# Attention of a macaron block: sixteen pairs of heads written out instead of looped, with the exponentials' scale in a register

## The chip, the cores and the metric

The kernel runs on one core of one Trainium2 chip. The metric is the time of one execution on the device in microseconds (us), as the median of repeated runs. The profile shows one execution; its own time stands beside its span below.

## What is computed

Input x has 2 batches of 2048 tokens with 256 features. The block is FFN, attention, FFN, each behind a layer norm and with a residual:

```
x = x + 0.5 * ffn(layernorm(x))
x = x + attention(layernorm(x))
x = x + 0.5 * ffn(layernorm(x))

# attention, 16 heads of 16 features
q, k, v = x @ w_q.T, x @ w_k.T, x @ w_v.T
scores  = (q @ k.T) / sqrt(16), -1e9 above the diagonal
out     = softmax(scores) @ v @ w_o.T + b_o

# ffn: weights are signs (+1 / -1), 512 -> 1024 -> 1024 -> 256
h = 2 * relu(s0 * [x, -x] @ W0);  h = 2 * relu(s1 * h @ W1);  s2 * h @ W2
```

## The kernel before

The program has three phases. Phase A (up to about 480 us) is the first FFN and the q, k, v projections, which go to scratch in HBM. Phase B is attention; it lasts from about 475 to 1300 us, and the change lies in it. Phase C is the output projection and the second FFN.

**Phase B works on 16 "pairs"**, a pair being two heads of one batch (2 batches x 8). A pair has four chunks of 512 queries, and chunk i needs 2i+2 **steps** (causal), so a pair has 20 steps: chunk 0 has steps 0 and 1, chunk 1 steps 2 to 5, chunk 2 steps 6 to 11, chunk 3 steps 12 to 19. A step has 4 slots (two blocks of 128 keys for each of two heads). For each slot:

- TensorE writes the transposed scores into one of three PSUM banks (`scores`, L1191, four matmuls of 32 columns at L1201);
- ScalarE takes the exponential into `probs` (L1161) and frees the bank;
- GpSimd zeroes what lies above the diagonal (L1114), in the diagonal steps alone;
- three steps later (`PV_LAG`) TensorE multiplies with v (`products`, L1206, matmuls at L1222) into `ctx_ps`, which at a chunk's end ScalarE copies to `ctx_out` (L1150) and SyncE stores (L1066).

The softmax's maximum comes from a **max pass**, which runs ahead of the scores. It has 40 "units" a pair (TensorE L568 and L573, VectorE's maximum L588) and 4 "turns", one per chunk: TensorE turns the maxima of a chunk into a row (L577), VectorE copies it to `m_row` (L601), and SyncE writes that row with two small DMAs into rows of the q operand (`sp_rows`, L603 to L608), so that the score matmul subtracts it. The first scores of a chunk wait for these DMAs: `rows_in` at L1197. The turn of chunk 2 stands in the pair's own step 3, that of chunk 3 in step 9; those of chunks 0 and 1 are made in the pair before.

The order is a table. `OWN_POINTS` and `AHEAD_POINTS` (L66, L67) say after which slot (4 x step + slot) of a pair each unit or turn is issued; `PV_POINTS` (L61) says after which slot of a step the product and the copy of a finished chunk are issued. The next pair's q, k and v are loaded into the other buffer by `load_pair` (L297): 16 DMAs for q and k and one for v, issued by SyncE once the last product of the pair before is done. TensorE waits for q and k at the start of step 9 (`load_wait`, L1230).

Two pairs make a **body**. Body 0 and body 7 are straight code, bodies 1 to 6 are a loop on every engine (L1095, L1118, L1136, L1174, L1250); within the loop what the engines wait for is computed in registers. SyncE's order within a pair is written by hand (L1074):

```
order = [turns[0], "load", 0, 1, turns[1]] + turns[2:3] + [2] + turns[3:4] + [3]
```

`turns[0]` is the pair's own turn of chunk 2, "load" the 17 loads, and a number the store of that chunk's context. All these DMAs are issued from the one queue of SyncE, one after the other. The last slot of a body takes bank 1 out of turn (L544).

Of the kernel before, what the change touches and what calls it, by code (L numbers as in the profile page):

```python
# [49 lines left out]
BODY_PAIRS = 2  # L50
BODIES = BATCH * PAIRS // BODY_PAIRS
# [11 lines left out]
TURN_DELAY = (2, 7, 3)  # L63


OWN_POINTS = (1, 2, 3, 8, 9, 12, 13, 15, 15, 16, 19, 21, 22, 25, 27, 28, 29, 31, 33, 34, 39)  # L66
AHEAD_POINTS = (39, 41, 41, 44, 46, 47, 51, 52, 52, 54, 56, 57, 59, 62, 63, 66, 68, 68, 71, 73, 75, 77, 77)  # L67
# [181 lines left out]
def build(nc, x, w_q, w_k, w_v, w_o, b_o, k0, k1, k2, s0, s1, s2, out):  # L249
# [8 lines left out]
    with ExitStack() as top:  # L258
# [239 lines left out]
        def with_turns(lo, hi):  # L498

            seq = []  # L500
            for n in range(lo, hi):
                seq.append(units[n])
                seq += [("turn", i) for i in range(QCH - 1) if last_unit[i] + TURN_DELAY[i] == n]
            return seq

        AHEAD = with_turns(0, LEAD)
        OWN = with_turns(LEAD, UNITS) + [("turn", QCH - 1)]
        assert len(AHEAD) == len(AHEAD_POINTS) and len(OWN) == len(OWN_POINTS)
        assert len(AHEAD) + len(OWN) == S_USES and S_USES % 2 == 0
# [17 lines left out]
        def schedule(u, last):  # L527

            plan = [[] for _ in range(4 * STEPS)]
            work = [(u, x) for x in OWN] + [(1 - u, x) for x in AHEAD]  # L530
            for use, ((buf, x), point) in enumerate(zip(work, OWN_POINTS + AHEAD_POINTS)):
                if buf == u or not last:
                    plan[point].append((buf, x, use))
            return plan

        def diagonal(s):
            return chunk_of[s] * TPC <= step_slots(s)[0][0]

        body_steps = [(u, s) for u in range(BODY_PAIRS) for s in range(STEPS)]
        LOAD_STEP = AHEAD_POINTS[0] // 4  # L540
        OUT_PROJ_STEP = STEPS - 6
        EXPS, NSTEP = 4 * len(body_steps), len(body_steps)

        def bank(k):  # L544

            return 1 if k == EXPS - 1 else k % ST_BANKS

        def bank_free(k):

            return next(n for n in range(k - 1, k - EXPS, -1) if bank(n % EXPS) == bank(k)) + 1  # L550
# [503 lines left out]
        with ExitStack() as st:  # L1054
# [7 lines left out]
            @block.sync  # L1062
            def _(sp):
                def store(pair, n, i):
                    wait(sp, se.ctx_done, n + 1)
                    sp.dma_start(ctx_scr[bass.ds(pair, 1), :, i * CH:(i + 1) * CH].rearrange("o p n -> (o p) n"),  # L1066
                                 ctx_out[:, i % 2, :]).then_inc(ctx_st[i % 2], 16)

                def body(it, last):
                    for u in range(BODY_PAIRS):  # L1070
                        pair = it * BODY_PAIRS + u
                        base = pair * S_USES + len(AHEAD)
                        turns = [(b, x[1], use) for step in schedule(u, last and u == 1) for b, x, use in step if x[0] == "turn"]
                        order = [turns[0], "load", 0, 1, turns[1]] + turns[2:3] + [2] + turns[3:4] + [3]  # L1074
                        for x in order:
                            if x == "load":
                                wait(sp, se.pv_done, pair * STEPS)
                                if last and u == 1:
                                    load_ctx(sp, 0, 0)
                                else:  # L1080
                                    load_pair(sp, 1 - u, pair + 1)
                                continue
                            if last and u == 1 and x == QCH - 2:
                                wait(sp, sc.ctx_n, 1)
                                load_ctx(sp, 0, 1)
                            if isinstance(x, int):
                                store(pair, pair * QCH + x, x)
                            else:
                                sp_rows(sp, x[0], x[1], base + x[2])
# [12 lines left out]
            def _(pool):  # L1102
                def body(it):
                    for g, (u, s) in enumerate(body_steps):
                        if not diagonal(s):
                            continue
                        i = chunk_of[s]
                        for par in range(2):
                            kb, _, c0 = step_slots(s)[2 * par]
                            w = (kb - TPC * i + 1) * P - c0  # L1110
                            pool.wait_ge(se.exp_done, it * EXPS + 4 * g + 2 * par + 2)
                            pool.sem_inc(se.gate_pool, 1)
                            view = probs[:, g % P_SLOTS, 2 * par:2 * par + 2, c0:c0 + w]
                            nc.gpsimd.affine_select(out=view, in_=view, compare_op=ALU.is_ge, fill=0.0,  # L1114
                                                    base=c0 - (kb - TPC * i) * P, pattern=[[0, 2], [1, w]],
                                                    channel_multiplier=-1).then_inc(se.mask_done, 1)

                with pool.Fori(0, BODIES - 1) as it:  # L1118
                    body(it)
                body(BODIES - 1)  # L1120

            @block.vector
            def _(dve):
# [3 lines left out]
                def body(it, last):  # L1127
                    for u in range(BODY_PAIRS):
                        pair = it * BODY_PAIRS + u
                        for step in schedule(u, last and u == 1):  # L1130
                            for buf, x, use in step:
                                i = x[1] if x[0] == "turn" else x[1] // TPC
                                owner = pair if buf == u else pair + 1
                                dve_item(buf, x, pair * S_USES + len(AHEAD) + use, (len(AHEAD) + use) % 2, owner * QCH + i)

                with dve.Fori(0, BODIES - 1) as it:  # L1136
                    body(it, False)
                body(BODIES - 1, True)

            @block.scalar  # L1140
            def _(act):
                ends = [g + PV_LAG for g, (u, s) in enumerate(body_steps) if s + 1 == STEPS or chunk_of[s + 1] != chunk_of[s]]

                def body(it, first=False, last=False):
                    def evacuate(n, body=0):

                        stored = BODY_PAIRS * QCH * 8
                        wait(act, se.pv_done, it * NSTEP + (body * NSTEP + ends[n] - PV_LAG + 1))
                        wait(act, ctx_st[n % 2], it * stored + (body * stored + n // 2 * 16))
                        nc.scalar.activation(ctx_out[:, n % 2, :], ctx_ps[:, :], ACT.Copy).then_inc(se.ctx_done, 1)  # L1150

                    for g, (u, s) in enumerate(body_steps):
                        for j, (kb, h, c0) in enumerate(step_slots(s)):
                            k = 4 * g + j
                            if first and k == 4 * (P_SLOTS - 1):
                                act.wait_ge(sa.qk_st, NCH * 128)
                                act.wait_ge(sa.v_st, NCH * 64)
                            if j == 0:
                                wait(act, se.pv_done, it * NSTEP + (g - P_SLOTS + 1))
                            wait(act, se.st_ready, it * EXPS + k + 1)  # L1160
                            nc.scalar.activation(probs[:, g % P_SLOTS, j, c0:CH], st_ps[bank(k)][:, c0:CH], ACT.Exp,  # L1161
                                                 scale=exp_scale[:, 0:1]).then_inc(se.exp_done, 1)
                            if j == PV_POINTS[s] and g in ends:
                                evacuate(ends.index(g))
                            if j == PV_POINTS[s] and g + NSTEP in ends and not first:
                                evacuate(ends.index(g + NSTEP), -1)
                    if last:
                        act_ln_sqrt(ln3, 0)
                        for n, g in enumerate(ends):
                            if g >= NSTEP:  # L1170
                                evacuate(n)
# [245 lines left out]
```

## Time and profile before

| | us |
|---|---|
| median of 3 runs | 1689.33 |
| lowest, highest | 1683.36, 1690.95 |
| the profiled execution's own time | 1687.42 |
| its span, first to last instruction | 1685.7 |
| TensorE busy in it | 1610.8 (96%) |
| VectorE busy | 1158.1 (69%) |
| ScalarE busy | 948.2 (56%) |
| GpSimd busy | 160.1 (9%) |

The page cuts the span in 40 slices of 42 us; attention is slices 12 to 31. A matmul's start is measured and its end modelled, so TensorE's busy share says little of whether it could have gone faster; for that one looks at when the next group starts. The line L1201 is a score matmul, L1222 a product, L568 and L573 the max pass, L1161 an exponential.

### The profile page before, as it was taken

Reading aid. Unit: us, or ns where it says so; the run is one execution under the profiler, and the core shown is the slowest. Engines: PE = TensorE matmul, PEld = TensorE weight load, DVE = VectorE, ACT = ScalarE, POOL = GpSimd, SP = SyncE. Lnnn points to the kernel's source line nnn. Section 1 sums busy time; section 2 is a strip of 40 time slices with the busy share of each in tenths; the row PEclk is TensorE's granted clock in tenths of the full one; section 3 lists DMA queues with packets and bytes.
Section 4 is the critical chain, followed back from the end, with each engine's and each line's share of the span. In section 5 each row is a group of like instructions: output and inputs, shape, how many; then the busy total and the mean of one; then the engine's idle time right before and its main releaser. Section 6 shows DMA issues by size and latency. Waiting matters only on the chain.

```text
span 1685.7 us, 40071 instructions
## 1 busy us (share of the span) xinstructions
PE 1610.8 (96%) x14224; PEld 731.9 (43%) x14224; DVE 1158.1 (69%) x1746; ACT 948.2 (56%) x1703; POOL 160.1 (9%) x320
## 2 busy tenths in 40 slices
PE   6899999999989999898999999999997899999998
PEld 3455555555533333333333333333332455555554
DVE  6545543454589888787887878878886556666632
ACT  2223223232279999797997989889997222222211
POOL 5200000000011111111111111111110000000000
PEclk9999999999999999999999999999999899999999
DMA  5011013110131112220122202222213111113000
GB/s 172 0 51 50 0 50 87 50 36 14 49 104 50 37 51 65 59 65 26 49 65 59 65 30 51 59 60 63 59 44 102 51 51 50 50 50 110 15 12 13
DMA packets 115790, 89.42 MB, mean 53 GB/s; under 512 B 76080, under 2 KB 95152, under 8 KB 115632
## 3 DMA queue, kind: packets, MB, share of 16 engines
q1 hardware_dynamic: 115632, 87.20, 18.0%
q8 instruction: 113, 1.85, 0.5%
q14 instruction: 45, 0.37, 0.1%
HBM read 49.15 MB, written 37.75 MB: 52 GB/s over the span
## 4 chain that ended last, share of the span: by engine, by line
PE 87%; DVE 3%; issue 3%; ACT 2%; DMA 2%; SPq 2%; DVEq 0%; ACTq 0%
PE ffn_mm L400 26%; PE ffn_mm L1201 16%; PE ffn_mm L1222 13%; PE ffn_mm L388 7%; PE ffn_acc L416 7%; PE ffn_acc L568 5%; PE ffn_tr L568 5%; PE ffn_mm L667 3%; PE ffn_acc L679 2%; ACT probs L1161 2%; PE ffn_acc L488 1%; PE ffn_tr L375 1%; PE ffn_tr L573 1%; DVE qk L1282 1%; DMA qk<-ctx_scr 1%
## 5 line engine op out<-in xcount | busy, mean ns | idle before, releaser
L1161 ACT ACTIVATE probs<-ffn_mm,exp_scale 128x512 f32<-128x512 f32 (+3 forms) x1280 | 705.5, 641 | 96.4 <-PE ffn_mm L1201 90.7
L1201 PE MATMUL ffn_mm<-qk 66*32 66x512 f16 (+7 forms) x5120 | 413.5, 359 | 25.2 <-issue 19.9
L588 DVE TENSOR_REDUCE m_part<-ffn_acc 128x2 f32<-128x1024 f32 (+1 forms) x314 | 351.2, 1119 | 76.4 <-PE ffn_acc L568 44.1
L400 PE MATMUL ffn_mm<-ffn_h1h,w 128*128 128x512 f16 x1024 | 389.4, 380 | 7.5 <-DVE ffn_h2l L453 7.5
L400 PE MATMUL ffn_mm<-ffn_h1l,w 128*128 128x512 f16 x1024 | 389.2, 380 | 0.0
L588 DVE TENSOR_REDUCE m_part<-ffn_tr 128x2 f32<-128x1024 f32 (+3 forms) x326 | 328.0, 1006 | 28.6 <-PE ffn_tr L573 15.4
L1222 PE MATMUL ffn_mm<-probs,v 128*32 128x512 f32 (+3 forms) x2560 | 307.7, 538 | 2.3
L446 ACT ACTIVATE ffn_h2h<-ffn_mm 128x512 f16<-128x512 f32 x128 | 76.2, 598 | 309.2 <-PE ffn_mm L400 294.5
L1201 PEld LDWEIGHTS ffn_mm<-qk 66*32 66x32 f16 (+1 forms) x5120 | 131.5, 94 | 252.3 <-ACT probs L1161 136.0
L453 DVE SCALAR_TENSOR_TENSOR ffn_h2l<-ffn_mm,ffn_h2h 128x512 f16<-128x512 f32 x128 | 86.3, 688 | 188.5 <-ACT ffn_h2h L446 188.5
L1114 POOL TENSOR_SCALAR_AFFINE_SELECT probs<-probs 128x256 f32<-128x256 f32 (+1 forms) x256 | 108.0, 422 | 734.8 <-ACT probs L1161 734.6
L400 PEld LDWEIGHTS ffn_mm<-ffn_h1h,w 128*128 128x128 f16 x1024 | 100.5, 98 | 126.0 <-DVE ffn_h2l L453 8.0
L446 ACT ACTIVATE ffn_h1h<-ffn_mm 128x512 f16<-128x512 f32 x128 | 76.5, 598 | 139.8 <-PE ffn_mm L388 139.8
L400 PEld LDWEIGHTS ffn_mm<-ffn_h1l,w 128*128 128x128 f16 x1024 | 100.5, 98 | 117.9 <-issue 1.3
L568 PE MATMUL ffn_acc<-qk 64*128 64x512 f16 (+1 forms) x628 | 117.3, 370 | 3.6 <-DVE m_part L588 2.8
L568 PE MATMUL ffn_tr<-qk 64*128 64x512 f16 (+3 forms) x652 | 114.5, 346 | 0.5
L416 PE MATMUL ffn_acc<-w,ffn_h2h 128*128 128x256 f16 x512 | 113.8, 273 | 0.3 <-DVE ffn_h2l L453 0.3
L416 PE MATMUL ffn_acc<-w,ffn_h2l 128*128 128x256 f16 x512 | 113.7, 273 | 0.0
L453 DVE SCALAR_TENSOR_TENSOR ffn_h1l<-ffn_mm,ffn_h1h 128x512 f16<-128x512 f32 x128 | 88.6, 692 | 35.6 <-ACT ffn_h1h L446 35.1
L388 PE MATMUL ffn_mm<-ffn_xh,w 128*128 128x512 f16 x256 | 99.3, 388 | 3.5 <-DVE ffn_xl L432 2.4
L388 PE MATMUL ffn_mm<-ffn_xl,w 128*128 128x512 f16 x256 | 99.2, 388 | 0.0
L1222 PEld LDWEIGHTS ffn_mm<-probs,v 128*32 128x32 f32 x2560 | 74.4, 110 | 32.9 <-ACT ctx_out L1150 8.1
(99 smaller groups left out, 1104.9 us busy)
## 6 DMA issues: line engine op xcount, KB each, us to landing
qk<-qk_scr SPq DMA_DIRECT2D x256, 64.0 KB, 2.6
ctx_scr<-ctx_out SPq DMA_DIRECT2D x64, 256.0 KB, 2.8
qk<-ctx_scr SPq DMA_DIRECT2D x64, 256.0 KB
v_scr<-v_pad SPq DMA_DIRECT2D x32, 256.0 KB, 2.9
v<-v_scr SPq DMA_DIRECT2D x16, 512.0 KB, 4.6
x_res<-L_attn_x SPq DMA_DIRECT2D x8, 512.0 KB, 3.8
qk_scr<-qk_hi SPq DMA_DIRECT2D x32, 128.0 KB, 1.8
qk_scr<-qk_lo SPq DMA_DIRECT2D x32, 128.0 KB, 1.8
```

Source lines behind the costliest of these rows:

```text
L388: ins = nc.tensor.matmul(f.mm[:, m % 4, :], w0[:, kt, m * P:(m + 1) * P], part[:, kt, :], start=(kt == 0 and part is f.xh), stop=(kt == DT ...
L400: ins = nc.tensor.matmul(f.mm[:, m % 4, :], w1[:, kt, m * P:(m + 1) * P], part[:, kt, :], start=(kt == 0 and part is f.h1h), stop=(kt == H ...
L416: ins = nc.tensor.matmul(f.acc[:, t // 2, t % 2 * D:(t % 2 + 1) * D], part[:, kt, t * P:(t + 1) * P], w2[:, kt, :], start=(kt == 0 and par ...
L446: nc.scalar.activation(dst[:, m, :], f.mm[:, m % 4, :], ACT.Relu).then_inc(hi, 1)
L453: nc.vector.scalar_tensor_tensor(out=dst[:, m, :], in0=f.mm[:, m % 4, :], scalar=0.0, in1=src[:, m, :], op0=ALU.max, op1=ALU.subtract).the ...
L568: ins = nc.tensor.matmul(s_ps[slot][:, h, 0:w], q_part(u, h, HEAD_ROWS[h], slice(t * P, (t + 1) * P)), k_part(u, h, HEAD_ROWS[h], slice(r ...
L588: nc.vector.tensor_reduce(m_part[u][:, t, :, r], s_ps[slot][:, :, 0:w], AX.X, ALU.max).then_inc(sb.s_done, 1)
L667: ins = nc.tensor.matmul(f.mm[:, j, :], w_t[:, j // DT, kt, j % DT * P:(j % DT + 1) * P], src[:, kt, :], start=(kt == 0), stop=(kt == DT - 1))
L1114: nc.gpsimd.affine_select(out=view, in_=view, compare_op=ALU.is_ge, fill=0.0, base=c0 - (kb - TPC * i) * P, pattern=[[0, 2], [1, w]], chan ...
L1161: nc.scalar.activation(probs[:, g % P_SLOTS, j, c0:CH], st_ps[bank(k)][:, c0:CH], ACT.Exp, scale=exp_scale[:, 0:1]).then_inc(se.exp_done, 1)
L1201: ins = nc.tensor.matmul(st_ps[bank(k)][c:c + 32, c0:CH], k_part(u, h, rows, slice(kb * P + c, kb * P + c + 32)), q_part(u, h, rows, slice ...
L1222: ins = nc.tensor.matmul(ctx_ps[row:row + 32, c0:CH], v_buf[u][:, kb, h * 32:(h + 1) * 32], probs[:, g % P_SLOTS, j, c0:CH], start=start, ...
```

## The change

1. **No loops in phase B.** All 16 pairs are straight code on all five engines, with constants for every wait. The bank goes by `k % 3` throughout.
2. **The scale of the exponential** is read once from `exp_scale` into a register of ScalarE and given to each of the 1280 instructions from there, in place of a 128x1 operand.
3. **The table** becomes `ITEM_POINTS`, with twice the point plus one bit that says whether the item stands behind the product of that slot. Every bit is 1, so the items stand where they stood.
4. **The wait for the next pair's q and k** stands before the first unit that reads them (step 9, last slot) and no longer at the start of step 9.
5. **SyncE's order** is no longer a list. It follows the same walk over steps and slots as the other engines: a turn's DMAs at its item, a store at the slot of the copy, and the loads at step `PV_LAG - 1` at the slot `PV_POINTS` names.

```
-        def bank(k):
-
-            return 1 if k == EXPS - 1 else k % ST_BANKS
+        def bank(k):
+            return k % ST_BANKS
...
-                        order = [turns[0], "load", 0, 1, turns[1]] + turns[2:3] + [2] + turns[3:4] + [3]
...
-                body(0, False)
-                with sp.Fori(1, BODIES - 1) as it:
-                    body(it, False)
-                body(BODIES - 1, True)
+                for pair in range(ALL_PAIRS):
+                    last = pair == ALL_PAIRS - 1
+                    for s in range(STEPS + (PV_LAG if last else 0)):
+                        g = pair * STEPS + s
+                        for j in range(4):
+                            for _, owner, x, use in items(pair, s, j) if s < STEPS else ():
+                                if x[0] == "turn":
+                                    sp_rows(sp, owner % 2, x[1], use)
+                            if j == PV_POINTS[s % STEPS] and g in ends:
+                                n = ends.index(g)
+                                if last and n == len(ends) - 2:
+                                    wait(sp, sc.ctx_n, 1)
+                                    load_ctx(sp, 0, 1)
+                                store(n // QCH, n, n % QCH)
+                            if j == PV_POINTS[s % STEPS] and s == PV_LAG - 1:
+                                wait(sp, se.pv_done, pair * STEPS)
+                                if last:
+                                    load_ctx(sp, 0, 0)
+                                else:
+                                    load_pair(sp, 1 - pair % 2, pair + 1)
...
-                            nc.scalar.activation(probs[:, g % P_SLOTS, j, c0:CH], st_ps[bank(k)][:, c0:CH], ACT.Exp,
-                                                 scale=exp_scale[:, 0:1]).then_inc(se.exp_done, 1)
+                scale_now = act.alloc_register("exp_scale")
+                act.reg_load(scale_now, exp_scale[0:1, 0:1].bitcast(U32))
...
+                        nc.scalar.activation(probs[:, g % P_SLOTS, j, c0:CH], st_ps[bank(k)][:, c0:CH], ACT.Exp,
+                                             scale=scale_now).then_inc(se.exp_done, 1)
...
+                def max_pass(pair, s, j, after):
+                    for late, owner, x, use in items(pair, s, j):
+                        if late != after:
+                            continue
+                        if owner != pair and x == units[0]:
+                            load_wait(owner % 2, owner // 2)
+                        pe_item(owner % 2, x, use % 2, use - 1, owner * QCH + x[1] + 1 if x[0] == "turn" else None)
```

**Where instructions move: SyncE, around step 2 of the second pair** (the pair whose operands are in `qk1`). L1066 is the store of chunk 3 of the pair before, L607 with `m_row` the two DMAs of this pair's turn of chunk 2, and L303 is the first of the 17 loads of the next pair; 14 more of these stand between L304 and the one of v. Before:

```order
L1066 DMA ctx_scr<-ctx_out 128x512 [waits b_ctx_done]
L607 DMA qk1<-m_row 2x4x128 [waits b_s_done]
L607 DMA qk1<-m_row 2x4x128
L303 DMA qk0<-qk_scr 16x2048 [waits b_pv_done]
L304 DMA qk0<-qk_scr 16x2048
...
L305 DMA v0<-v_scr 128x16x64
L1066 DMA ctx_scr<-ctx_out 128x512 [waits b_ctx_done] x2
```

The same place now (the lines are 1 to 2 lower):

```order
L1064 DMA ctx_scr<-ctx_out 128x512 [waits b_ctx_done]
L302 DMA qk0<-qk_scr 16x2048 [waits b_pv_done]
L303 DMA qk0<-qk_scr 16x2048
...
L304 DMA v0<-v_scr 128x16x64
L605 DMA qk1<-m_row 2x4x128 [waits b_s_done]
L605 DMA qk1<-m_row 2x4x128
L1064 DMA ctx_scr<-ctx_out 128x512 [waits b_ctx_done] x2
```

The two DMAs of the turn of chunk 2 stood before the loads and now stand behind all 17 of them. It is so in each of the first 15 pairs; in the last one the 8 DMAs of `load_ctx` stand in the loads' place.

**TensorE at the start of step 9 of the first pair.** L1201 is a score matmul, L1222 a product. Before, with the wait for the next pair's q and k (`b_qk_in1`) on the third row:

```order
L1201 MATMUL ffn_mm<-qk 32x512 [waits b_exp_done]
L1201 MATMUL ffn_mm<-qk 32x512 x3
L1201 MATMUL ffn_mm<-qk 32x512 [waits b_qk_in1,b_exp_done]
L1201 MATMUL ffn_mm<-qk 32x512 x3
L1201 MATMUL ffn_mm<-qk 32x512 [waits b_exp_done]
L1201 MATMUL ffn_mm<-qk 32x512 x3
L1222 MATMUL ffn_mm<-probs,v 32x512 [waits b_exp_done,b_ctx_done]
```

Now, the end of the same step (L1172 is a score matmul, L575 the turn of chunk 3, L566 the first unit of the next pair):

```order
L1172 MATMUL ffn_mm<-qk 32x512 [waits b_exp_done]
L1172 MATMUL ffn_mm<-qk 32x512 x3
L575 MATMUL ffn_acc<-ident_h,m_col 16x128 [waits b_m_cols,b_s_done]
L566 MATMUL ffn_tr<-qk 128x128 [waits b_qk_in1,b_s_done]
L566 MATMUL ffn_tr<-qk 128x128
```

The wait has moved down by four score groups and a product.

## Rows read from the trace of the kernel before

**Rows 1.** The page: busy time of each engine, the clock, and the chain
```profile
PE 1610.8 (96%) x14224; PEld 731.9 (43%) x14224; DVE 1158.1 (69%) x1746; ACT 948.2 (56%) x1703; POOL 160.1 (9%) x320
...
PE 87%; DVE 3%; issue 3%; ACT 2%; DMA 2%; SPq 2%; DVEq 0%; ACTq 0%
```
**Rows 2.** Stretch of 50 us in attention: busy PE, PEld, DVE, ACT, POOL, clock, DMA
```profile
1150.00:1200.00 50.00, 49.46 (x634) 17.78 (x636) 43.78 (x57) 46.08 (x86) 6.85 (x17) 1.00 0.21 55
```
**Rows 3.** ScalarE's timeline, copies of chunk 0: start, duration
```profile
487.84 0.59 ACT L1150 ACTIVATE ctx_out<-ffn_mm 128x512 f32<-128x512 f32 x1
...
537.00 0.66 ACT L1150 ACTIVATE ctx_out<-ffn_mm 128x512 f32<-128x512 f32 x1
...
636.58 0.59 ACT L1150 ACTIVATE ctx_out<-ffn_mm 128x512 f32<-128x512 f32 x1
...
691.40 0.59 ACT L1150 ACTIVATE ctx_out<-ffn_mm 128x512 f32<-128x512 f32 x1
...
740.71 0.59 ACT L1150 ACTIVATE ctx_out<-ffn_mm 128x512 f32<-128x512 f32 x1
...
1160.10 0.59 ACT L1150 ACTIVATE ctx_out<-ffn_mm 128x512 f32<-128x512 f32 x1
```
**Rows 4.** TensorE's timeline where the loop turns, first two of five: idle before
```profile
678.49 0.81 PE L1201 MATMUL ffn_mm<-qk 66*32 66x512 f16 x8 [3.92 <-issue]
...
783.07 1.04 PE L1201 MATMUL ffn_mm<-qk 66*32 66x512 f16 x8 [4.37 <-issue]
```
**Rows 5.** Stretches around the second turn of the loop, columns as rows 2
```profile
779.00:781.00 2.00, 0.00 (x0) 0.00 (x0) 0.32 (x1) 0.15 (x1) 0.41 (x1) 1.00 0.09 13
781.00:783.00 2.00, 0.00 (x0) 0.00 (x0) 0.00 (x0) 0.00 (x0) 0.00 (x0) 0.55 0.02 4
783.00:785.00 2.00, 1.93 (x14) 0.36 (x14) 0.30 (x1) 1.26 (x2) 0.00 (x0) 0.50 0.03 8
```
**Rows 6.** The page: queues of instructions, packets and MB
```profile
q8 instruction: 113, 1.85, 0.5%
```
**Rows 7.** ScalarE in 629 to 1200 us by shape: count, busy, mean ns
```profile
L1161 ACT ACTIVATE probs<-ffn_mm,exp_scale 128x512 f32<-128x512 f32 x637 | 389.2, 703 | 40.0 <-PE ffn_mm L1201 39.1
...
L1150 ACT ACTIVATE ctx_out<-ffn_mm 128x512 f32<-128x512 f32 x44 | 26.9, 610 | 0.0
```
**Rows 8.** ScalarE's timeline, 21 exponentials without a gap
```profile
717.11 11.78 ACT L1161 ACTIVATE probs<-ffn_mm,exp_scale 128x512 f32<-128x512 f32 x21
```
**Rows 9.** Waits in 700 to 1100 us: total, times, longest
```profile
PEld ffn_mm L1201 <- ACT probs L1161: 59.1, 204, 0.6
...
ACT probs L1161 <- PE ffn_mm L1201: 49.3, 72, 4.7
```
**Rows 10.** SyncE's timeline in the second pair
```profile
533.15 0.34 SPq L1066 DMA_DIRECT2D ctx_scr<-ctx_out  x1
534.78 1.26 SPq L607 DMA_DIRECT2D qk<-m_row  x2
536.09 0.39 SPq L303 DMA_DIRECT2D qk<-qk_scr  x1
...
541.15 1.67 SPq L304 DMA_DIRECT2D qk<-qk_scr  x1
...
544.72 0.43 SPq L305 DMA_DIRECT2D v<-v_scr  x1
545.20 3.62 SPq L1066 DMA_DIRECT2D ctx_scr<-ctx_out  x2
```
**Rows 11.** TensorE's timeline, steps 4 to 6 of the same pair
```profile
536.41 0.71 PE L1201 MATMUL ffn_mm<-qk 66*32 66x384 f16 x8
...
539.63 0.68 PE L1201 MATMUL ffn_mm<-qk 128*32 128x128 f16 x12
```
**Rows 12.** The chain in 525 to 545 us: the first scores of step 6
```profile
539.70 0.60 PE ffn_mm L1201 x12
```
**Rows 13.** The chain in 668 to 690 us: a turn's DMAs, then the loop's turn
```profile
672.92 0.64 SPq L607
673.61 1.73 DMA qk<-m_row
675.34 3.15 issue
```
**Rows 14.** Landing of v's load in 530 to 560 us
```profile
DMA to landing us min/median/max: 4.6/4.6/4.6
```
**Rows 15.** Landing of the context's store at 545.20, right behind v's load
```profile
DMA to landing us min/median/max: 4.8/4.8/4.8
```
**Rows 16.** Landing of the context's store at 562.93, alone
```profile
DMA to landing us min/median/max: 2.4/2.4/2.4
```
**Rows 17.** TensorE's timeline, first scores of step 9 of the third pair
```profile
598.53 0.62 PE L1201 MATMUL ffn_mm<-qk 66*32 66x512 f16 x8 [0.83 <-DMA qk<-qk_scr]
```

More of the change, by code:

```diff
@@ L496, in build @@
         last_unit = {i: max(n for n, x in enumerate(units) if x[1] // TPC == i) for i in range(QCH)}
[L498 to L509, printed above, removed]
+        PERIOD, due = [], []
+        for n in range(2 * UNITS):
+            PERIOD.append((n // UNITS, units[n % UNITS]))
+            due += [(n + TURN_DELAY[i], n // UNITS, i) for i in range(QCH) if last_unit[i] == n % UNITS]
+            PERIOD += [(d, ("turn", i)) for at, d, i in due if at == n]
+        PERIOD = PERIOD[PERIOD.index((0, units[LEAD])):PERIOD.index((1, units[LEAD]))]
+        AHEAD = [x for d, x in PERIOD if d == 1]
+        assert len(PERIOD) == S_USES and len(ITEM_POINTS) == S_USES and S_USES % 2 == 0
         chunk_of = [i for i in range(QCH) for _ in range(2 * i + 2)]
@@ L1067, in store @@
                                  ctx_out[:, i % 2, :]).then_inc(ctx_st[i % 2], 16)
[L1069 to L1073, printed above, removed]
-                        order = [turns[0], "load", 0, 1, turns[1]] + turns[2:3] + [2] + turns[3:4] + [3]
[L1075 to L1089, printed above, removed]
                 sp_rows(sp, 0, 1, AHEAD.index(("turn", 1)))
@@ L1102, in _ @@
             def _(pool):
[L1103 to L1120, printed above, removed]
+                for g in range(ALL_STEPS):
+                    s = g % STEPS
+                    if not diagonal(s):
+                        continue
+                    i = chunk_of[s]
+                    for par in range(2):
+                        kb, _, c0 = step_slots(s)[2 * par]
+                        w = (kb - TPC * i + 1) * P - c0
+                        pool.wait_ge(se.exp_done, 4 * g + 2 * par + 2)
+                        pool.sem_inc(se.gate_pool, 1)
+                        view = probs[:, g % P_SLOTS, 2 * par:2 * par + 2, c0:c0 + w]
+                        nc.gpsimd.affine_select(out=view, in_=view, compare_op=ALU.is_ge, fill=0.0,
+                                                base=c0 - (kb - TPC * i) * P, pattern=[[0, 2], [1, w]],
+                                                channel_multiplier=-1).then_inc(se.mask_done, 1)
             @block.vector
@@ L1136, in _ @@
-                with dve.Fori(0, BODIES - 1) as it:
-                    body(it, False)
-                body(BODIES - 1, True)
+                for pair in range(ALL_PAIRS):
+                    for s in range(STEPS):
+                        for j in range(4):
+                            for _, owner, x, use in items(pair, s, j):
+                                i = x[1] if x[0] == "turn" else x[1] // TPC
+                                dve_item(owner % 2, x, use, use % 2, owner * QCH + i)
@@ L1173, in _, with evacuate @@
-                body(0, first=True)
-                with act.Fori(1, BODIES - 1) as it:
-                    body(it)
-                body(BODIES - 1, last=True)
+                scale_now = act.alloc_register("exp_scale")
+                act.reg_load(scale_now, exp_scale[0:1, 0:1].bitcast(U32))
+                def evacuate(n):
+                    wait(act, se.pv_done, ends[n] - PV_LAG + 1)
+                    wait(act, ctx_st[n % 2], n // 2 * 16)
+                    nc.scalar.activation(ctx_out[:, n % 2, :], ctx_ps[:, :], ACT.Copy).then_inc(se.ctx_done, 1)
@@ L1178, in _ @@
+                act_ln_sqrt(ln3, 0)
+                evacuate(len(ends) - 1)
             @block.tensor
@@ L1249, in _, with scores @@
-                body(0, first=True)
-                with pe.Fori(1, BODIES - 1) as it:
-                    body(it)
-                body(BODIES - 1, last=True)
+                def scores(g, j):
+                    pair, s = divmod(g, STEPS)
+                    i = chunk_of[s]
+                    kb, h, c0 = step_slots(s)[j]
+                    k = 4 * g + j
+                    if j == 0 and s == first_step[i]:
+                        wait(pe, se.rows_in, (pair * QCH + i + 1) * 32)
+                    wait(pe, se.exp_done, bank_free(k))
+                    rows = ALL_ROWS[h]
+                    for c in range(0, P, 32):
+                        ins = nc.tensor.matmul(st_ps[bank(k)][c:c + 32, c0:CH], k_part(pair % 2, h, rows, slice(kb * P + c, kb * P + c + 32)),
+                                               q_part(pair % 2, h, rows, slice(i * CH + c0, (i + 1) * CH)), start=True, stop=True,
+                                               tile_position=(0, c))
+                    ins.then_inc(se.st_ready, 1)
@@ new lines, in products @@
+                def products(g):
+                    pair, s = divmod(g, STEPS)
+                    i = chunk_of[s]
+                    start = s == first_step[i]
+                    final = s + 1 == STEPS or chunk_of[s + 1] != i
+                    if s == 0:
+                        wait(pe, v_in[pair % 2], (pair // 2 + 1) * 16)
+                    if start:
+                        wait(pe, se.ctx_done, pair * QCH + i)
+                    if diagonal(s):
+                        wait(pe, se.mask_done, pair * (QCH * TPC) + i * TPC + 2 * (s - first_step[i] - 2 * i) + 2)
+                    wait(pe, se.exp_done, 4 * g + 4)
+                    for j, (kb, h, c0) in enumerate(step_slots(s)):
+                        row = 32 * (2 * h + kb % 2)
+                        ins = nc.tensor.matmul(ctx_ps[row:row + 32, c0:CH], v_buf[pair % 2][:, kb, h * 32:(h + 1) * 32],
+                                               probs[:, g % P_SLOTS, j, c0:CH], start=start, stop=final,
+                                               tile_position=(0, row))
+                    ins.then_inc(se.pv_done, 1)
@@ L1255, in build @@
+                for g in range(ALL_STEPS - PV_LAG, ALL_STEPS):
+                    products(g)
         with ExitStack() as st:
```

146 lines of the change are left out of this document (42 added, 104 removed).

## The prediction

> **What bounds the kernel now.** I read the page first. TensorE is busy 96% of the span and carries 87% of the chain [rows 1]. In attention all three large engines are close to full: in a stretch of 50 us TensorE is busy 49.5, ScalarE 46.1 and VectorE 43.8 us [rows 2]. So no engine has much to give, and what counts is any stall that stops TensorE.
>
> The pace comes from the copies of chunk 0, one per pair [rows 3]. In straight code a pair takes 537.00 - 487.84 = 49.16 us. Inside a body of the loop it takes 740.71 - 691.40 = 49.31 us; across the loop's turn it takes 691.40 - 636.58 = 54.82 us. From 636.58 to 1160.10 lie ten pairs and five turns of the loop: 523.52 us, where ten pairs at 49.31 would be 493.1. **The five turns cost 30.4 us.** TensorE stands still 3.9 and 4.4 us in the first two, with no engine holding it [rows 4], and then runs on at a clock of 0.50 to 0.55, which is 1.2 GHz, until it has worked for some us [rows 5]: 54.82 - 49.31 = 5.5 us is 3.9 of standing still and 1.6 of slow clock.
>
> **The change, part by part.**
>
> *Loops out.* The five turns go, and with them their slow clock: **-30.4 us**. The work under them is not hidden by anything, since all engines stand still there [rows 5]. The loop's pairs pace like straight ones (49.31 against 49.16), so the registers cost 0.15 us a pair; over 12 pairs, -1.8 us. A straight program must fetch its code, but the one before did too: the queue of instructions brought 1.85 MB in 113 packets [rows 6], and 2 x 14224 matmuls and weight loads [rows 1] at 64 bytes, the size that 1.85 MB over 28,448 gives, are just that. So a loop's body was fetched anew each time, and nothing is added: 0.
>
> *Scale in a register.* A 512-wide exponential takes 703 ns, the copy of the same shape, which has no 128x1 operand, 610 [rows 7]. Back to back an exponential takes 11.78 / 21 = 0.56 us [rows 8]. So each of a pair's 80 exponentials becomes up to 0.09 us shorter, up to 7.4 us of ScalarE's 45 per pair. No row shows a register in that place; were it dearer than the operand, ScalarE's 4 idle us per pair cover 0.05 us on each. What TensorE gets of it is bounded below by 0 and above by VectorE, which is next at 43.8 of 50: 49.3 x (1 - 43.8/50) = 6.1 us per pair. TensorE's weight loads wait on exponentials 59.1 us in 400, mostly while the matmul before still runs, and ScalarE waits on TensorE 49.3 [rows 9]: TensorE is the one that sets the pace in half of the places. I take **-2 us per pair**, nearer to 0 because TensorE itself is busy all but 0.5 us in 50.
>
> *SyncE's order.* This is the large term. The turn of chunk 2 (two DMAs) now stands behind the 17 loads. Worked out on the second pair, which is straight code [rows 10]. Before: the store of the last context is issued at 533.15, the turn's DMAs at 534.78, the loads from 536.09, v's at 544.72. Now the loads follow the store at once, at 533.15 + 0.34 = 533.5; the wait that they have (the last product) is met, since the copy that the store waited for needed the same product. v's load is issued 544.72 - 536.09 = 8.63 us after the first, at 542.1, and the turn's two DMAs at 542.6 and 543.2. Who waits for them? TensorE, at the first scores of step 6 [rows 11, 12]: in rows 11 the widths 384 and then 128 are those of chunk 1's diagonal, and the first four of the twelve at 539.63 end it; step 6 begins at 539.70. **The DMAs that it needs are issued 2.9 us after it is due**, where they used to be issued 4.9 us before. Everything stands behind that wait on TensorE: the scores, the products and the units that feed VectorE and ScalarE.
>
> How long until they land? Alone, 0.64 + 0.05 + 1.73 = 2.4 us from the first's issue [rows 13], which is 545.0. But v's load, issued 0.5 us before, takes 4.6 us [rows 14], and the store issued right behind it takes 4.8 where one alone takes 2.4 [rows 15, 16]: it lands behind v. By this the turn's DMAs land at 546.7 to 547.4. I take 547.0 for the range 545.0 to 547.4: **a stall of 547.0 - 539.7 = 7.3 us per pair** (5.3 to 7.7). One issue among the 17 took 1.67 us instead of 0.42 [rows 10]; without it the stall is 1.25 shorter, 4.1 at the least.
>
> The Trainium skill, "DMA: Bandwidth & Descriptors", section on queues, rings and completion order, says that descriptors of one DMA engine start in ring order, but that a DMA which uses few rings may complete before an earlier one that uses all. If the turn's small DMAs passed v's load so, the stall would be the 5.3 us of the lower end; the store's 4.8 us speak for waiting, but the store is large.
>
> *The clock after the stall.* A stall of 3.9 to 4.4 us was followed by the low clock, at 1.6 us in the first turn of the loop and on average (30.4 - 5 x 4)/5 = 2.1 us. Nothing in the new stall is shorter. I take **+2.0 us per pair** (1.5 to 3.4).
>
> *The wait for q and k.* It moves down by most of a step. It held TensorE for 0.83 us in one pair [rows 17] and less in the others; at most 0.8 us a pair, and the new stall covers it anyway: 0. The bank that is taken in turn at a body's end: one slot in 160, 0. In the last pair eight DMAs of 256 KB stand before the turn instead of the 17; I count it like the others. In the first pair the load waited on phase A's stores, and the turn's DMAs are late by less; I count it as nothing.
>
> **The sum.** Fifteen pairs at +7.3 + 2.0 - 2.0 = +7.3 give +109.5; the loop's turns -30.4, the registers -1.8. Together +77. On the profiled execution's own time of 1687.4 that is 1765 us; the median of the runs shown is 2 us higher, less than this can tell. **Predicted: 1765 us**, 4.6% slower. The gain at the loop's turns is real, but 15 new stalls, each longer than one of the five old ones, more than take it back.
>
> **Rivals.**
>
> *A: the row DMAs are not late enough to matter (faster).* It needs them on time, 7.3 us earlier than I have them, for instance if SyncE issued the loads in half the time. Then only the gains are left: 1687.4 - 30.4 - 1.8 - 16 x 2 = 1623 us. The point from which the sign turns is a stall plus clock of (32.2 + 30)/15 = 4.1 us a pair. Against it speaks plain arithmetic: 17 issues of 0.5 us cannot be made before step 6. Chance 0.07.
>
> *B: the small DMAs pass v's load, and the faster exponentials give TensorE 3 us.* Stall 5.3, clock 1.8, gain 3: 15 x 4.1 - 32.2 = +29, 1717 us. Chance 0.13.
>
> *C: the scale gives nothing and the clock is low for longer* (each stall is nearly twice as long as those of the loop). Stall 7.7, clock 3.4, gain 0: 15 x 11.1 - 32.2 = +134, 1822 us. Chance 0.10.
>
> *D: the change does little: straight code starves an engine.* The Trainium skill, "Runtime: NRT & Kernel Launch", section on instruction fetch, says that code is fetched ahead in sequence and that a taken branch breaks this. The trace agrees: 3.9 us stand at a turn of the loop [rows 4] and the straight pairs run at 49.16. If straight code did stall, the pairs' pace of body 0 would show it. Below 0.02.
>
> **How the numbers follow.** Forecast 0.69, A 0.07, B 0.13, C 0.10, D 0.01. No change from the time before is what a measurement of this kernel can't tell from it, about 0.5% or 8 us. The forecast's own range is 1730 to 1795; to hold 8 in 10 it reaches down towards B and a little up to C: 1708 to 1805. Faster is A and a corner of B (a stall of 4.1 us with the full gain): 0.08. Within 0.5%: 0.03. Slower: 0.89.
>
> **What would show it.** In the profile after: chunk 0's copies evenly 56 to 57 us apart, with no longer pair among them; TensorE idle 7 us before a score matmul in each pair, put down to the DMA of `m_row`; a granted clock of 0.5 after it; exponentials of about 610 ns; no idle of 4 us put down to nothing every second pair. I am wrong if pairs take under 51 us, if the idle before step 6 is below 4 us, or if a new stall stands elsewhere.

## The result, and the profile after

The changed kernel takes **1787.8 us** (median of 4 runs, 1786.8 to 1791.3) against 1686.3 us before (4 runs, 1682.7 to 1691.0). The ratio is 1.0586, 95% interval [1.0563, 1.0608]: 5.9% slower. The profiled execution took 1787.4 us, 100.0 more than the one before.

The page of the changed kernel, its busy times, the strip of TensorE's granted clock, the instructions' queue, the chain, and the score matmuls:

```profile
PE 1620.2 (91%) x14224; PEld 729.0 (41%) x14224; DVE 1158.2 (65%) x1746; ACT 862.8 (48%) x1703; POOL 162.1 (9%) x320
...
PEclk9999999999998889888989899888999899999999
...
q8 instruction: 95, 1.56, 0.4%
...
PE 77%; SPq 8%; DVE 8%; DMA 4%; issue 1%; ACT 1%; DVEq 0%
...
L1172 PE MATMUL ffn_mm<-qk 128*32 128x512 f16 (+7 forms) x5120 | 417.1, 367 | 111.7 <-DMA qk<-m_row 109.5
```

Before, SyncE's queue held 2% of the chain and TensorE 87% [rows 1]; now the queue has 8% and TensorE 77%. The last line says why: before score matmuls TensorE stood 111.7 us, and 109.5 of it ended with the landing of `m_row`'s DMAs. In the kernel before the same matmuls stood behind 25.2 us, of which 19.9 were the five turns of the loop ("issue"):

```profile
L1201 PE MATMUL ffn_mm<-qk 66*32 66x512 f16 (+7 forms) x5120 | 413.5, 359 | 25.2 <-issue 19.9
```

ScalarE has 85 us less work (862.8 against 948.2); what that is worth, e2 shows.

The copies of chunk 0 in ScalarE's timeline, first, second, third and last pair (start, duration), which answer to [rows 3]:

```profile
484.74 0.59 ACT L1131 ACTIVATE ctx_out<-ffn_mm 128x512 f32<-128x512 f32 x1
...
538.91 0.59 ACT L1131 ACTIVATE ctx_out<-ffn_mm 128x512 f32<-128x512 f32 x1
...
597.19 0.59 ACT L1131 ACTIVATE ctx_out<-ffn_mm 128x512 f32<-128x512 f32 x1
...
1352.01 0.59 ACT L1131 ACTIVATE ctx_out<-ffn_mm 128x512 f32<-128x512 f32 x1
```

14 periods in 1352.01 - 538.91 = 813.1 us: 58.08 us a pair, evenly, where a pair took 49.0 to 49.8 us before and 54.1 to 56.2 across a turn of the loop. The first pair takes 54.17.

The chain from the copy to step 6 of the second pair (start, duration, what), which answers to [rows 10, 12]. L302 is a load of q or k, L304 the load of v, L605 the issue of the turn's two DMAs:

```profile
534.45 0.60 ACT ctx_out L1131
535.45 0.43 SPq L302
...
540.37 1.65 SPq L302
...
544.38 0.43 SPq L304
544.85 0.93 SPq L605
545.82 3.18 DMA qk<-m_row
549.04 1.05 PE ffn_mm L1172 x8
```

TensorE's timeline there, and the stretches around it (columns as [rows 2]):

```profile
541.48 0.24 PE L1172 MATMUL ffn_mm<-qk 128*32 128x128 f16 x4
549.04 1.05 PE L1172 MATMUL ffn_mm<-qk 66*32 66x512 f16 x8 [7.32 <-DMA qk<-m_row]
```

```profile
541.00:543.00 2.00, 0.72 (x13) 0.29 (x10) 1.82 (x2) 0.72 (x3) 0.81 (x2) 1.00 0.18 53
543.00:545.00 2.00, 0.00 (x0) 0.00 (x0) 0.00 (x0) 0.00 (x0) 0.00 (x0) 0.69 0.45 139
...
549.00:551.00 2.00, 1.96 (x18) 0.46 (x22) 0.33 (x1) 1.08 (x2) 0.00 (x0) 0.50 0.00 0
551.00:553.00 2.00, 2.00 (x16) 0.31 (x8) 0.89 (x1) 0.60 (x1) 0.00 (x0) 0.50 0.00 0
553.00:555.00 2.00, 2.00 (x24) 0.69 (x24) 1.11 (x1) 1.19 (x2) 0.00 (x0) 0.75 0.00 0
```

This is the forecast's picture: 17 issues in one row, the turn's DMAs behind them, 7.32 us of standing still, then a granted clock of 0.50 (1.2 GHz) for about 5 us of work. The clock fell within the stall: 0.69 is its mean from 543 to 545 us. The wait occurs 15 times in pairs 1 to 15, 106.7 us in all, 7.1 each:

```profile
PE ffn_mm L1172 <- DMA qk<-m_row: 106.7, 15, 7.6
```

### The profile page after: what moved, and what is told of

It is laid out like the page before. It is cut to its first block, busy times and chain, and to the rows that moved or that the text cites. A ratio compares the mean times of both kernels' runs of the same rounds, so it can differ in the third digit from the quotient of the medians.

```text
span 1785.6 us, 36023 instructions
## 1 busy us (share of the span) xinstructions
PE 1620.2 (91%) x14224; PEld 729.0 (41%) x14224; DVE 1158.2 (65%) x1746; ACT 862.8 (48%) x1703; POOL 162.1 (9%) x320
## 3 DMA queue, kind: packets, MB, share of 16 engines
q8 instruction: 95, 1.56, 0.4%
## 4 chain that ended last, share of the span: by engine, by line
PE 77%; SPq 8%; DVE 8%; DMA 4%; issue 1%; ACT 1%; DVEq 0%
PE ffn_mm L399 24%; PE ffn_mm L1172 13%; PE ffn_mm L1192 11%; PE ffn_mm L387 6%; PE ffn_acc L415 6%; DVE m_part L586 5%; PE ffn_acc L566 4%; PE ffn_tr L566 4%; DMA qk<-m_row 3%; SPq L302 3%; SPq L303 3%; PE ffn_mm L665 3%; PE ffn_acc L677 2%; PE ffn_acc L487 1%; PE ffn_tr L374 1%
## 5 line engine op out<-in xcount | busy, mean ns | idle before, releaser
L1143 ACT ACTIVATE probs<-ffn_mm 128x512 f32<-128x512 f32 (+3 forms) x1280 | 616.4, 539 | 284.9 <-PE ffn_mm L1172 268.8
L1172 PE MATMUL ffn_mm<-qk 128*32 128x512 f16 (+7 forms) x5120 | 417.1, 367 | 111.7 <-DMA qk<-m_row 109.5
L1192 PE MATMUL ffn_mm<-probs,v 128*32 128x512 f32 (+3 forms) x2560 | 317.0, 555 | 0.4 <-POOL probs L1106 0.4
L1172 PEld LDWEIGHTS ffn_mm<-qk 128*32 128x32 f16 (+1 forms) x5120 | 126.4, 95 | 325.4 <-DMA qk<-m_row 112.4
L566 PE MATMUL ffn_acc<-qk 64*128 64x512 f16 (+1 forms) x628 | 118.5, 373 | 3.6 <-DVE m_part L586 2.8
L566 PE MATMUL ffn_tr<-qk 64*128 64x512 f16 (+3 forms) x652 | 116.8, 353 | 2.9 <-DVE m_part L586 0.5
```

The lines of the kernel that those rows point to most:

```text
L566: ins = nc.tensor.matmul(s_ps[slot][:, h, 0:w], q_part(u, h, HEAD_ROWS[h], slice(t * P, (t + 1) * P)), k_part(u, h, HEAD_ROWS[h], slice(r ...
L1172: ins = nc.tensor.matmul(st_ps[bank(k)][c:c + 32, c0:CH], k_part(pair % 2, h, rows, slice(kb * P + c, kb * P + c + 32)), q_part(pair % 2, ...
L1192: ins = nc.tensor.matmul(ctx_ps[row:row + 32, c0:CH], v_buf[pair % 2][:, kb, h * 32:(h + 1) * 32], probs[:, g % P_SLOTS, j, c0:CH], start= ...
```

## The experiments

**My theory.** The order of SyncE's queue alone makes the kernel slower: the turn's DMAs are issued behind 17 loads, land late also because v's load is ahead of them, and the slow clock follows from the stall. The straight code is worth what the loop's turns cost, the register something. **The rivals**: straight code has a cost of its own; the DMAs are late for another reason; the register is worth what ScalarE saves, or nothing. The kernel before was measured again beside e1 to e4 (1687.1 us), e5 to e8 (1690.2) and e9 to e11 (1687.3); each ratio is to the one beside it.

### e1: the turn first, as it was

```
-                            if j == PV_POINTS[s % STEPS] and s == PV_LAG - 1:
+                            if j == 1 and s == PV_LAG:
                                 wait(sp, se.pv_done, pair * STEPS)
```

> The changed kernel with one thing put back: the 17 loads are issued behind the turn of chunk 2 (step 3, slot 1) instead of before it. My theory (the stall before step 6 is the turn's DMAs standing behind the loads, and the slow clock after it follows from the stall) expects no idle before step 6, no low clock in attention, pairs evenly 48.0 to 49.0 us apart, and 1687 - 32 - 16 x (0.7 to 2) = 1623 to 1644 us. The rival, that straight code itself slows the pairs, expects pairs above 50 us and over 1687 us.

Measured: 1644.1 us, the upper end of what I expected, ratio to before 0.9746 [0.9724, 0.9768]. One line, which moves the loads behind two small DMAs, is worth 1787.8 - 1644.1 = **143.7 us**. Chunk 0's copies:

```profile
487.93 0.59 ACT L1131 ACTIVATE ctx_out<-ffn_mm 128x512 f32<-128x512 f32 x1
...
536.50 0.59 ACT L1131 ACTIVATE ctx_out<-ffn_mm 128x512 f32<-128x512 f32 x1
...
1216.49 0.59 ACT L1131 ACTIVATE ctx_out<-ffn_mm 128x512 f32<-128x512 f32 x1
```

679.99 / 14 = 48.57 us a pair. Against the changed kernel's 58.08 that is 9.51, of which 7.11 is standing still; the other **2.4 us** is the slow clock and its trail. Idle before all score matmuls is 2.1 us in this run. The clock strip of the page (one digit for 41 us) shows 9 in attention up to 1232 us; its one 8 is the slice from 1232 to 1273 us, with the output projection and the end of attention:

```profile
PEclk9999999999999999999999999999998999999999
...
L1172 PE MATMUL ffn_mm<-qk 128*32 128x512 f16 (+7 forms) x5120 | 398.3, 354 | 2.1 <-ACT probs L1143 1.8
```

So straight code has no cost of its own that shows in the pairs, and the low clock was the stall's. This version beats both kernels.

### e2: the same with the operand

```
-                act.reg_load(scale_now, exp_scale[0:1, 0:1].bitcast(U32))
...
-                                             scale=scale_now).then_inc(se.exp_done, 1)
+                                             scale=exp_scale[:, 0:1]).then_inc(se.exp_done, 1)
```

> As e1, and the exponentials' scale again from the 128x1 operand. What it takes over e1 is what the register is worth without the stall. If TensorE alone sets the pace, nothing (same as e1); by my term of the prediction 2 us a pair, 32 us more than e1; by what shows between stalls in the changed kernel (about 0.7 us a pair) 11 us more. Against the kernel before it is the straight code alone: 1687 - 32 = 1655 us.

Measured: 1652.8 us, ratio 0.9797 [0.9778, 0.9816]. Straight code alone is worth 1687.1 - 1652.8 = **34.3 us** (I had 32.2), and the register on top of it **8.7 us**, 0.54 a pair. The chains of the two pages, e2 and then e1, show what became of ScalarE:

```profile
PE 84%; ACT 7%; DVE 4%; issue 2%; DMA 2%; SPq 1%; DVEq 0%
```

```profile
PE 88%; DVE 8%; DMA 2%; SPq 1%; issue 1%; ACT 0%; DVEq 0%
```

ScalarE's share of the chain is 7% with the operand and 0% with the register. It works 5.3 us a pair less (861.2 us of the span against 946.3) and stands 4.9 us a pair longer before exponentials (142.4 against 63.6).

### e3: the kernel before with the loads first

```
-                        order = [turns[0], "load", 0, 1, turns[1]] + turns[2:3] + [2] + turns[3:4] + [3]
+                        order = ["load", turns[0], 0, 1, turns[1]] + turns[2:3] + [2] + turns[3:4] + [3]
```

> The kernel before, its loops and its operand kept, with SyncE's order alone changed: the loads before the turn. My theory expects the same stall of 7 us before step 6 and about 2.3 us of slow clock in 15 pairs: 1687 + 15 x 9.4 = 1828 us, if the loop's turns cost what they did. The rival, that the stall needs the straight code, expects 1687.

Measured: 1837.7 us, ratio 1.0889 [1.0871, 1.0907]: 1837.7 - 1687.1 = 150.6 us for two entries of a list that change places, 10 more than I expected. TensorE's timeline has both stalls side by side, the loop's turn and then the new one:

```profile
710.69 1.04 PE L1201 MATMUL ffn_mm<-qk 66*32 66x512 f16 x8 [4.38 <-issue]
...
736.28 1.04 PE L1201 MATMUL ffn_mm<-qk 66*32 66x512 f16 x8 [8.32 <-DMA qk<-m_row]
```

The new stall takes 7.6 us on average in pairs 1 to 15. It needs neither the straight code nor the register.

### e4: the kernel before with the register

```
-                                                 scale=exp_scale[:, 0:1]).then_inc(se.exp_done, 1)
+                                                 scale=scale_now).then_inc(se.exp_done, 1)
```

with the same `reg_load` ahead of body 0.

> The kernel before with the scale in a register and nothing else. ScalarE's 512-wide exponential falls from 703 to about 600 ns. Theory that ScalarE holds TensorE up in part of the pair: -0.7 to -2 us a pair, 1655 to 1676 us. Theory that TensorE alone sets the pace: 1687.

Measured: 1673.4 us, ratio 0.9919 [0.9901, 0.9937], 13.8 us less. ScalarE by shape in 629 to 1200 us (count, busy, mean ns, idle before), against [rows 7]:

```profile
L1161 ACT ACTIVATE probs<-ffn_mm 128x512 f32<-128x512 f32 x648 | 351.7, 598 | 63.1 <-PE ffn_mm L1203 56.2
```

703 ns have become 598, and the idle time before them has grown from 40 to 63 us: a good part of what ScalarE saves it waits. In the loop the register gives 5 us more than in straight code (13.8 against 8.7). The trace says where: TensorE's idle time at the five turns of the loop adds up to 14.3 us, where it was 19.9. Why a turn is shorter with the register, I did not test.

### e5: v's load behind the turn

The 16 loads of q and k stay ahead of the turn, v's goes behind it:

```
                                     sp_rows(sp, owner % 2, x[1], use)
+                                    if s == PV_LAG and not last:
+                                        load_v(sp, 1 - pair % 2, pair + 1)
```

> The changed kernel, with v's load alone put behind the turn: 16 loads of q and k, the turn's two DMAs, v. The turn is issued 0.47 us earlier. If its DMAs land late in the changed kernel because they stand behind v's load on the DMA engines, they now land 2.4 us after their issue instead of 4.15: the stall falls from 7.1 to about 4.9 us, and the whole by 15 x 2.2 = 33 us, to about 1755 us (a little less if the slow clock is shorter too). If they land late for another reason (any DMA does so there), only the 0.47 us go: 7 us, 1781 us.

Measured: 1755.9 us, ratio 1.0391 [1.0350, 1.0431], 32 us less than the changed kernel. The chain in the second pair:

```profile
542.78 0.62 SPq L606
543.45 1.75 DMA qk<-m_row
545.25 0.67 PE ffn_mm L1176 x8
```

The issue comes 2.07 us earlier than in the changed kernel's second pair (542.78 against 544.85), of which v's own issue is 0.47; most of the rest is the long issue among the loads, 1.65 us there and 0.67 here. The landing is the point: **1.75 us after the second issue's start, where it was 3.18**. The stalls of pairs 1 to 14 are 3.7 to 5.8 us, 4.6 on average (I had 4.9), and in the last pair, whose eight context loads are still ahead, 7.4. The first pair has no stall.

So v's load ahead of the small DMAs is what made them late. In the changed kernel's second pair v's load lands at 548.90 us and the turn's DMAs at 549.00; in each of the first 15 pairs TensorE goes on within 0.4 us of v's landing, once 0.01 us before it. A load of v issued behind them does not hold them up: in e5 it is issued at 544.11, 1.1 us before they land. Which part of the DMA path keeps the order, no run shows.

The slow clock did not shrink with the stall. Chunk 0's copies are 55.72 us apart on average (14 periods); less e1's 48.57 and the stall's 4.6, 2.5 us remain, where the stall of 7.1 left 2.4.

### e6: eight loads before the turn, nine behind

```
-                                    load_pair(sp, 1 - pair % 2, pair + 1)
+                                    load_pair(sp, 1 - pair % 2, pair + 1, (0,))
```

and `load_pair(..., (1,))` with v behind the turn.

> The changed kernel, with the first head's 8 loads before the turn and the 9 others behind it. The 8 issues take 3.7 us from 7.8 us into the pair, so the turn goes out at 11.6 and lands at 14.0 to 14.5, where step 6 is due at 13.7: a stall of 0.3 to 0.8 us. My theory of the slow clock (it follows a stall of several us, and costs 2.4 of the 9.5 us a pair) expects no low clock here, pairs of 49.0 us and 1644 + 15 x 0.5 = 1652 us. If any stall brings the low clock, 15 x 2.4 more: 1688 us.

Measured: 1663.2 us, ratio 0.9852 [0.9810, 0.9894], 11 more than I expected. TensorE's timeline in the sixth pair and in the last one, and the clock behind the first:

```profile
737.92 0.62 PE L1175 MATMUL ffn_mm<-qk 66*32 66x512 f16 x8 [0.90 <-DMA qk<-m_row]
...
1240.32 1.04 PE L1175 MATMUL ffn_mm<-qk 66*32 66x512 f16 x8 [7.37 <-DMA qk<-m_row]
```

```profile
737.00:739.00 2.00, 1.10 (x18) 0.35 (x18) 1.33 (x3) 0.84 (x3) 0.44 (x2) 1.00 0.31 93
739.00:741.00 2.00, 2.00 (x24) 0.54 (x18) 1.50 (x2) 1.61 (x4) 0.00 (x0) 1.00 0.42 137
```

The stalls of pairs 1 to 14 are at most 1.35 us, and only five of them reach 0.8 us. The granted clock stays at 1.00 after four of these five, that of 1.35 us among them; after one of 1.18 us it was 0.50 for about 3 us. What I had left out is the last pair, where the turn still stood behind the eight context loads, for 7.4 us with its slow clock. From the last copy of chunk 0 to the end this run takes 7.2 us more than e1, two thirds of the excess of 11; the rest is in the pairs, 49.34 us each instead of 49.0.

### e7: the wait for q and k put back

```
+                    if s == 9 and pair + 1 < ALL_PAIRS:
+                        load_wait((pair + 1) % 2, (pair + 1) // 2)
                     for j in range(4):
```

on top of e1, with the one before the unit taken out.

> e1 with the wait for the next pair's q and k back at the start of step 9. I had counted its move as nothing. q and k land about 2.1 us after v's issue, 21.8 us into the pair, and step 9 begins at 21.8: a stall of 0 to 0.8 us a pair, that is 1644 to 1656 us. What it takes over e1 is what moving the wait is worth once the large stall is gone.

Measured: 1643.6 us, ratio 0.9728 [0.9691, 0.9765], e1's within the intervals. The move is worth nothing that the times show. In the profiled executions chunk 0's copies are 48.44 us apart here and 48.57 in e1, so if it does anything, the new place costs 0.1 us a pair.

### e8: the output projection three steps later

```
-        OUT_PROJ_STEP = STEPS - 6
+        OUT_PROJ_STEP = STEPS - 3
```

> e1 with the first output projection three steps later in the last pair (after step 17 instead of 14). In e1 TensorE stands about 7 us there for the normalised context. If the work of steps 15 to 17 covers it, 5 to 7 us less (1638 us); if the layer norm that follows on VectorE only starts later and TensorE waits at the phase's end instead, nothing (1644 us).

Measured: 1646.2 us, ratio 0.9753 [0.9716, 0.9790]: nothing. TensorE waits at the phase's end instead: 12.6 us of idle before its next transposes, where e1 has 7.8 there and 3.6 before the projection. My 7 us for the latter were too many.

### e9, e10 and e11: what holds the pair at 48.57 us

e9 leaves out half of each maximum, e10 the mask matmuls of the max pass, e11 both:

```
-                nc.vector.tensor_reduce(m_part[u][:, t, :, r], s_ps[slot][:, :, 0:w], AX.X, ALU.max).then_inc(sb.s_done, 1)
+                nc.vector.tensor_reduce(m_part[u][:, t, :, r], s_ps[slot][:, :, 0:w // 2], AX.X, ALU.max).then_inc(sb.s_done, 1)
...
-                if r == i:
+                if False:
```

> e1 with VectorE reading half of each unit's scores for the maximum (that half is left out of the computation, everything else stands). VectorE's work falls from about 43 to some 23 us a pair. The question is what holds the pair at 48.57 us now that the exponentials are shorter. If TensorE alone does: no change, 1644 us. If VectorE holds it in part (its line is on the chain for 5% of the span, 80 us): 0.5 to 3 us a pair less, 1596 to 1636 us.

> e1 without the 64 mask matmuls a pair of the max pass (the maxima then cover keys above the diagonal too). Each group of four takes 0.21 us on TensorE, 16 groups a pair 3.4 us. If TensorE alone sets the pace, the pair falls by all of it: 1644 - 16 x 3.4 = 1590 us. If VectorE, at 43 us of 48.6, is next, it falls by less: half is 1617 us.

> Both e9 and e10. If TensorE alone sets the pace, as e10. If VectorE takes over once TensorE is lighter, this one shows the whole 3.4 us a pair and more, below 1590 us, while e10 shows a part.

| run | us | ratio to before | us less than e1 | us per pair, from chunk 0's copies |
|---|---|---|---|---|
| e1 | 1644.1 | 0.9746 [0.9724, 0.9768] | | 48.57 |
| e9 half the maximum | 1630.0 | 0.9673 [0.9652, 0.9693] | 14 | 47.72 |
| e10 no mask matmuls | 1618.0 | 0.9600 [0.9579, 0.9621] | 26 | 47.01 |
| e11 both | 1606.4 | 0.9529 [0.9511, 0.9547] | 38 | 46.30 |

VectorE holds the pair a little: taking away half of its reading (page: 898.5 us busy instead of 1157, 16 us a pair) gives 0.85 us a pair, and 0.7 on top of the lighter TensorE. The mask matmuls give 1.6 by themselves and 1.4 where VectorE is light too. I had expected 3.4 from them in that case, and under 1590 us for e11; it took 1606.4, so it was not VectorE that kept the rest back. TensorE's own busy time fell by 25.6 us without them (1559.9 against 1585.5), which is 1.6 a pair and not 3.4; why the rest does not come off, no run shows. With VectorE light TensorE has 94% of the chain, in e9 as in e11, and ScalarE 0%. So the pair is TensorE's, and VectorE adds 0.7 to 0.85 us to it.

## Why the prediction was right

Forecast 1765 us (1708 to 1805), slower with 0.89; measured 1787.8. The direction and the mechanism are the forecast's: the stall before step 6, its cause, its length and the slow clock behind it. Its signs came as named, but for the distance of the copies, which is 58.08 us and not 56 to 57. By its own steps, on the profiled executions (forecast +77, measured +100):

| term | forecast | measured | by |
|---|---|---|---|
| the loop's turns and registers | -32.2 | -34.3 | e2 |
| standing still before step 6, 15 pairs | +109.5 (7.3 each) | +106.7 (7.1) | the wait's row |
| slow clock after it, 15 pairs | +30 (2.0) | +36 (2.4) | 58.08 - 48.57 - 7.11 |
| scale in a register | -30 (2.0) | -8.7 (0.54) | e2 less e1 |
| the first pair | 0 | +5.6 | 54.17 - 48.57 |
| the last pair's projection | 0 | -3.8 | below |
| sum | +77 | +101.5 | |

The measured terms come from different executions, which differ by a few us among themselves, so 101.5 and 100 agree.

- **The stall** was built from rows of the straight second pair [rows 10 to 16] and came out within 0.2 us. Its parts agree too: the turn was issued 3.1 us after step 6 was due (forecast 2.9) and landed 4.15 us after its first issue (forecast 4.4). The choice between 2.4 us and "behind v" for the landing was right: the landing was 3.18 us after the second issue's start instead of 1.73 [rows 13], and e5 shows the cause by putting v's load behind. The Trainium skill ("DMA: Bandwidth & Descriptors", section on queues, rings and completion order) leaves open that a small DMA completes before a large earlier one; in the 15 pairs where v's load stood ahead it did so once, by less than 0.1 us, and gained nothing by it.
- **The slow clock** was taken from the loop's turns (2.1 us on average; one by one they come to 1.6 to 2.5) and measured 2.4. It followed every stall from 2.8 us up; e6 shows that stalls around 1 us mostly leave the clock alone.
- **The register is the term that was mis-sized**, and it makes up most of the miss (21 us of 23). I had a bound of 0 to 6.1 us a pair and took 2, "nearer to 0 because TensorE itself is busy". The step that failed is taking the count of waits [rows 9] for a share of the pace: weight loads waited on exponentials for 59.1 us in 400, but all score matmuls of the whole program stood behind no more than 25.2 us, 19.9 of them at the loop's turns. The exponentials did become 0.1 us shorter, as the copy's 610 ns said, and of the 5.3 us a pair that ScalarE saved, 4.9 went into its own waiting (e2). e9 to e11 show who holds the pair instead.
- **The first pair** was counted as nothing; it has a stall of 2.88 us and the slow clock. Little of it is left in the whole: this execution had come to the first copy 3.2 us sooner than e1's, and the second copy is 2.4 us later than there. Nor does e5, which issues the same 16 loads ahead, have a stall in this pair.
- **The last pair** I counted like the others, and it was (7.1 us). What comes back is at the output projection, whose context loads are issued ahead of the turn here: TensorE stands 1.5 us there instead of 3.6 in e1 and runs it in 3.7 us instead of 5.4. That the order of the loads is the reason was not tested.

TensorE's timeline at the projection, changed kernel:

```profile
1384.93 3.69 PE L487 MATMUL ffn_acc<-w_t,proj_in 128*128 128x256 f32 x16 [1.53 <-DVE proj_in L1251]
```

and in e1:

```profile
1242.22 5.38 PE L487 MATMUL ffn_acc<-w_t,proj_in 128*128 128x256 f32 x16 [3.63 <-DVE proj_in L1251]
```

- **Rival A** fell with the first copies' distance. **B** had the gain of the register too large and the landing too early. **C** was right that the scale gives nearly nothing. **D**: e2 runs at 49.13 us a pair on average, where body 0 took 49.16. Of the loop's term 2 us were missing in the forecast. The loop of VectorE and GpSimd starts with body 0 (L1136 and L1118 of the kernel before), not with body 1 as I described it, and the two pairs around that turn took 49.82 and 49.76 us; that this is the difference is not shown. The instructions' queue brought 1.56 MB instead of 1.85. My reading that the 1.85 MB were just 28,448 matmuls and weight loads was wrong, since these are as many now; the page counts 4048 instructions fewer (36023 against 40071), and whether they are the difference is not shown. That straight code costs nothing to fetch was right all the same.

Still open: why a turn of the loop is 1.1 us shorter with the register, and by what the small DMAs are kept behind v's load.

## What to carry to other kernels

When a program is written in another order, compare each queue that only issues DMAs too, and ask for every small DMA how long the row of issues ahead of it is and who waits for it: 17 issues, most of them 0.46 us apart, took about 5 us more than there was time for, and landing behind a large transfer nearly 2 more. Look for the gain of a shorter instruction in the gaps of the engine that sets the pace, not in the waits that its neighbours show. A stall of 3 to 7 us cost 1.6 to 2.5 us more in slow clock here, and that of 7.1 us no more than that of 4.6; one of about 1 us mostly cost nothing. So making a long stall shorter gives back only the stall, and making it very short gives back the clock too.

## What was not expected of the hardware

- Two DMAs of 2 KB, the first issued 0.5 us behind one of 512 KB on the same queue, had landed 4.15 us after that first issue, and 2.4 us after it where the large one was issued behind them.
- A 128x512 exponential takes 703 ns with a 128x1 scale and 598 to 600 with the scale from a register, no more than a copy of the same shape (610) that has no such operand.
- With 7 us of idleness the granted clock of 0.50 lasted from within the stall until about 5 us after it; with stalls of 0.86 to 1.35 us it stayed at 1.00 in four cases of five.
